# Twenty unread bf16 products among the scores of the first two batches, with their constant loaded earlier

## The diff under test

A new step, `unread`, issues a bf16 product of 96 rows, 120 columns of weights and 480 moving columns, with the constant `bcast_sb` on both sides. It writes the bank of `r_ps` that held the value tile before the last, and nothing reads it. Twenty such products stand in TensorE's order: nine between the second pair of scores of batch 0 and the next score products of batch 2, eight among the remaining scores of batch 0, one behind the first pair of scores of batch 1, and two behind its second and third pair, after the sums of batch 0. The first of them waits for the constant, for all value tiles but the last to be copied, and for the keys. The load of `bcast_sb` moves from behind the maxima of batch 1 to SyncE's order ahead of the object values' weights. The other numbers of the tables are shifted, with few changes in the order of neighbours; below are the tables of the score stretch.

```diff
-LD_BCAST = ((785,),)
-LD_HALVES = ((80,),)
-LD_SHIFT = ((600, 715),)
+LD_BCAST = ((591,),)
+LD_HALVES = ((116,),)
+LD_SHIFT = ((626, 732),)
...
-LD_WV_OBJ = ((570,),)
-LD_WV_OTH = ((559,),)
+LD_WV_OBJ = ((596,),)
+LD_WV_OTH = ((580,),)
...
-M_LOAD = ((709,), (778,), (976,), (1134,), (1299,), (1464,), (1608,), (1712,))
+M_LOAD = ((726,), (805,), (1007,), (1165,), (1330,), (1495,), (1639,), (1744,))
...
+UNREAD_AT = ((791, 795, 800, 804, 808, 812, 816, 820, 825, 842, 851, 857, 866, 870, 877, 886, 890, 897, 928, 932),)
...
 MAX_AT = (
-    (466, 489, 512, 534, 566), (592, 615, 648, 671, 696), (738, 763, 790, 817, 845), (941, 961, 981, 1016, 1054),
+    (487, 509, 532, 554, 586), (610, 632, 665, 685, 710), (763, 829, 859, 879, 899), (972, 992, 1012, 1047, 1085),
...
-MT_AT = ((689,), (742,), (957,), (1114,), (1263,), (1443,), (1589,), (1697,))
+MT_AT = ((706,), (771,), (988,), (1145,), (1294,), (1475,), (1620,), (1729,))
 SCORES = (
-    (754, 758, 772, 776, 786, 799, 803, 813, 826, 831), (840, 897, 899, 911, 915, 927, 934, 938, 946, 951),
+    (779, 783, 837, 846, 855, 864, 868, 875, 884, 888), (895, 925, 930, 944, 946, 958, 964, 970, 978, 982),
...
-DENS = ((853,), (990,), (1127,), (1307,), (1483,), (1601,), (1755,), (1858,))
+DENS = ((904,), (1021,), (1158,), (1339,), (1515,), (1632,), (1786,), (1889,))
...
+            def unread(_, i):
+
+                if i == 0:
+                    pe.wait_ge(load_in["bcast"], 16)
+                    pe.wait_ge(v_cast, NVT - 1)
+                    pe.wait_ge(k_rest, NKT)
+                bank = r_ps[0:NKEY, 1 - r_turn["value", 0, NVT - 1][0], 0:4 * NKEY]
+                nc.tensor.matmul(bank, bcast_sb[:, 0, :], bcast_sb[:, 0:4, :].rearrange("p a n -> p (a n)"), start=True, stop=True)
...
-                (V_AT, values), (Q_AT, project_q), (MAX_AT, scores_for_max), (MT_AT, transpose_max), (SCORES, scores),
+                (V_AT, values), (UNREAD_AT, unread), (Q_AT, project_q), (MAX_AT, scores_for_max), (MT_AT, transpose_max), (SCORES, scores),
```

More of the change, by code:

```diff
@@ L72 @@
 LD_TXT = ((7, 12, 16, 21),)
-LD_X = ((31,), (111,), (236,), (433,), (522,), (734,), (789,), (1085,))
+LD_X = ((31,), (126,), (236,), (454,), (543,), (751,), (812,), (1116,))
 LD_IP = ((26,),)
[L75 to L80, removed]
-LD_BCAST = ((785,),)
-LD_HALVES = ((80,),)
-LD_SHIFT = ((600, 715),)
-LD_WV = ((55,),)
-LD_WV_IP = ((329,),)
-LD_WV_OBJ = ((570,),)
-LD_WV_OTH = ((559,),)
-LD_WO = ((461,),)
-LD_BIAS = ((774,),)
@@ L90 @@
-V_STORE = ((299, 318, 437, 472, 720, 725, 739, 764, 769),)
+LD_SMALL = ((121,),)
+LD_ORDER = ((187,),)
+LD_OTH = ((136,),)
+LD_LATE = ((162,),)
+LD_IDENT = ((336,),)
+LD_DEN = ((747,),)
+LD_BCAST = ((591,),)
+LD_HALVES = ((116,),)
+LD_SHIFT = ((626, 732),)
+LD_WV = ((65,),)
+LD_WV_IP = ((360,),)
+LD_WV_OBJ = ((596,),)
+LD_WV_OTH = ((580,),)
+LD_WO = ((483,),)
+LD_BIAS = ((801,),)
+V_STORE = ((331, 349, 459, 494, 737, 742, 756, 791, 796),)
 Q_LOAD = (
-    (309, 322, 333, 346, 353, 375), (414, 420, 426, 442, 449, 484), (496, 509, 527, 539, 546, 563), (838, 844, 851, 857, 864, 870),
-    (960, 966, 987, 993, 1000, 1006), (1145, 1151, 1158, 1164, 1170, 1177), (1292, 1305, 1312, 1318, 1324, 1331),
-    (1470, 1476, 1483, 1489, 1496, 1513),
+    (340, 354, 365, 372, 378, 397), (435, 441, 448, 464, 470, 505), (518, 531, 548, 561, 567, 585), (893, 899, 906, 912, 919, 925),
+    (991, 998, 1018, 1024, 1031, 1037), (1176, 1182, 1189, 1195, 1202, 1208), (1324, 1336, 1343, 1349, 1356, 1362),
+    (1501, 1508, 1514, 1521, 1527, 1544),
@@ L95 @@
 )
 K_LOAD = (
-    (369, 382, 388, 394, 401, 407), (455, 466, 477, 490, 503, 516), (533, 552, 574, 581, 587, 594), (), (1012, 1019, 1025, 1032, 1038, 1044),
-    (), (1254, 1260, 1267, 1273, 1280, 1286), (),
+    (390, 403, 409, 416, 422, 429), (476, 488, 499, 511, 524, 537), (555, 574, 601, 607, 613, 620), (), (1044, 1050, 1056, 1063, 1069, 1076),
+    (), (1285, 1292, 1298, 1304, 1311, 1317), (),
 )
-M_LOAD = ((709,), (778,), (976,), (1134,), (1299,), (1464,), (1608,), (1712,))
+M_LOAD = ((726,), (805,), (1007,), (1165,), (1330,), (1495,), (1639,), (1744,))
@@ L101 @@
 INV_STACK = (
-    (929, 941, 949), (1051, 1066, 1074), (1198, 1212, 1219), (1369, 1381, 1394), (1540, 1582, 1589), (1669, 1684, 1691), (1830, 1836, 1843),
-    (1920, 1932, 1940),
-)
[L105 to L114, removed]
+    (959, 973, 980), (1082, 1098, 1105), (1229, 1243, 1251), (1401, 1413, 1425), (1572, 1614, 1620), (1700, 1715, 1722), (1861, 1868, 1874),
+    (1952, 1964, 1971),
+)
+V_LOAD = ((936, 987, 1013), (), (1112, 1121, 1171), (), (1407, 1432, 1441), (), (1750, 1755, 1759), ())
@@ new lines @@
+RES_LOAD = ((931,), (941,), (1436,), (1551,), (1707,), (1772,), (1894,), (2015,))
+OUT_STORE = ((1257,), (1419,), (1609,), (1734,), (1856,), (1978,), (2110,), (2138,))
+UNREAD_AT = ((791, 795, 800, 804, 808, 812, 816, 820, 825, 842, 851, 857, 866, 870, 877, 886, 890, 897, 928, 932),)
+FIRST_AT = ((65, 105, 131, 163),)
+IP_AT = ((196, 228, 260),)
+SMALL_AT = ((342,),)
+TURN_AT = ((363,),)
+LATE_AT = ((404, 422, 559),)
+V_AT = ((305, 323, 386, 458, 491, 513, 536, 614, 731),)
+Q_AT = ((276, 285, 295), (354, 366, 376), (439, 449, 477), (576, 590, 600), (655, 669, 714), (934, 949, 996), (1054, 1071, 1253), (1322, 1365, 1440))
@@ L115 @@
 MAX_AT = (
-    (466, 489, 512, 534, 566), (592, 615, 648, 671, 696), (738, 763, 790, 817, 845), (941, 961, 981, 1016, 1054),
-    (1097, 1120, 1157, 1190, 1213), (1239, 1258, 1278, 1301, 1329), (1398, 1421, 1450, 1479, 1529), (1554, 1577, 1597, 1623, 1648),
+    (487, 509, 532, 554, 586), (610, 632, 665, 685, 710), (763, 829, 859, 879, 899), (972, 992, 1012, 1047, 1085),
+    (1128, 1151, 1189, 1221, 1244), (1270, 1290, 1310, 1332, 1360), (1429, 1452, 1482, 1510, 1560), (1585, 1608, 1628, 1654, 1679),
@@ L118 @@
 )
-MT_AT = ((689,), (742,), (957,), (1114,), (1263,), (1443,), (1589,), (1697,))
+MT_AT = ((706,), (771,), (988,), (1145,), (1294,), (1475,), (1620,), (1729,))
 SCORES = (
[4 rows of a table removed]
[4 rows of a table added]
 )
-DENS = ((853,), (990,), (1127,), (1307,), (1483,), (1601,), (1755,), (1858,))
+DENS = ((904,), (1021,), (1158,), (1339,), (1515,), (1632,), (1786,), (1889,))
 NORMS = (
[4 rows of a table removed]
[4 rows of a table added]
 )
 ATTENDS = (
-    (1066, 1101, 1151), (1162, 1266, 1284), (1379, 1425, 1461), (1468, 1540, 1585), (1703, 1732, 1743), (1826, 1847, 1885),
-    (1940, 1963, 1974), (2016, 2040, 2049),
+    (1097, 1132, 1182), (1193, 1298, 1316), (1410, 1457, 1493), (1499, 1571, 1616), (1734, 1764, 1775), (1858, 1878, 1916),
+    (1971, 1995, 2006), (2047, 2071, 2081),
@@ L136 @@
 )
-O_AT = ((1175, 1198), (1343, 1362), (1512, 1558), (1627, 1655), (1783, 1805), (1908, 1923), (1999, 2059), (2074, 2086))
+O_AT = ((1206, 1230), (1374, 1394), (1543, 1589), (1658, 1687), (1815, 1836), (1939, 1954), (2030, 2090), (2105, 2118))
 LD_WK = ((7, 12, 16, 26),)
@@ L141 @@
 LD_OBJ = ((63,),)
-HI_WK = ((41, 59, 106, 140),)
-HI_TXT = ((50, 110, 114, 134),)
+HI_WK = ((50, 59, 91, 140),)
+HI_TXT = ((54, 95, 98, 134),)
 HI_WQ = ((190,),)
@@ L146 @@
 HI_WIP = ((122,),)
[L147 to L154, removed]
+HI_LATE = ((329,),)
+HI_WV = ((265,),)
+HI_WVIP = ((445,),)
+HI_WO = ((581,),)
+X_AT = ((205,), (310,), (392,), (512,), (624,), (898,), (1022,), (1287,))
+K_HIGH = ((212, 215, 218, 230, 262, 280, 372, 424, 442, 578),)
@@ L155 @@
+K_MID = ((222, 226, 277, 294, 306, 326, 380, 439, 457, 596),)
+SMALL_COPY = ((356,),)
 Q_HIGH = (
-    (256, 266, 285), (345, 361, 377), (439, 445, 469), (570, 582, 622), (681, 687, 718), (950, 956, 977), (1051, 1079, 1250),
-    (1303, 1345, 1421),
+    (288, 297, 317), (366, 382, 399), (460, 466, 489), (590, 602, 640), (699, 705, 732), (981, 987, 1008), (1082, 1110, 1281),
+    (1334, 1377, 1452),
 )
 Q_MID = (
-    (272, 291, 342), (367, 408, 414), (455, 475, 484), (614, 617, 645), (696, 707, 784), (988, 998, 1001), (1066, 1109, 1288),
@@ L161 @@
-    (1318, 1361, 1481),
-)
-MAX_HIGH = ((588,), (716,), (869,), (1085,), (1233,), (1368,), (1559,), (1671,))
-MAX_MID = ((620,), (725,), (913,), (1101,), (1248,), (1385,), (1573,), (1688,))
-MT_COPY = ((700,), (749,), (966,), (1124,), (1274,), (1454,), (1599,), (1703,))
+    (303, 323, 363), (388, 429, 436), (477, 495, 504), (631, 634, 662), (714, 725, 850), (1019, 1030, 1033), (1097, 1140, 1319),
+    (1349, 1392, 1512),
+)
+MAX_HIGH = ((608,), (730,), (919,), (1116,), (1264,), (1399,), (1590,), (1703,))
@@ L166 @@
+MAX_MID = ((637,), (741,), (942,), (1132,), (1279,), (1417,), (1604,), (1719,))
+MT_COPY = ((717,), (781,), (998,), (1156,), (1305,), (1486,), (1630,), (1734,))
 EXPS = (
[4 rows of a table removed]
-)
-DEN_COPY = ((900,), (1015,), (1152,), (1332,), (1508,), (1626,), (1780,), (1883,))
-INV_HIGH = ((923,), (1042,), (1192,), (1364,), (1535,), (1663,), (1806,), (1915,))
-INV_MID = ((937,), (1062,), (1207,), (1377,), (1550,), (1679,), (1819,), (1928,))
[4 rows of a table added]
+)
+DEN_COPY = ((929,), (1046,), (1183,), (1364,), (1540,), (1657,), (1811,), (1914,))
@@ L175 @@
```

(61 more changed lines are left out.)

## The computation

```python
q = _heads(hidden_states @ to_q_w)                       # 64 x 256 x 320
h_txt = _sdpa(q, _heads(ehs_txt @ to_k_w), _heads(ehs_txt @ to_v_w))
h_obj = _sdpa(q, _heads(ehs_obj @ to_k_object_w), _heads(ehs_obj @ to_v_object_w))
h_oth = _sdpa(q, _heads(ehs_oth @ to_k_others_w), _heads(ehs_oth @ to_v_others_w))
h_ip = _sdpa(q, _heads(ehs_ip @ to_k_ip_w), _heads(ehs_ip @ to_v_ip_w))
out = _merge(h_txt) + _merge(h_obj) + _merge(h_oth) + _merge(h_ip)
out = out @ to_out_w + to_out_b
out = out + residual
```

## Where the time went without the edit

| | |
|---|---|
| time, median of 3 runs | 222.32 us (222.16 to 223.24) |
| the profiled execution | 223.35 us |
| span of its slowest core (core 7) | 221.5 us |
| spans of the 8 cores | 216.6 to 221.5 us |
| TensorE busy (1906 products) | 193.5 us, 87% |
| VectorE busy | 144.4 us, 65% |
| ScalarE busy | 124.9 us, 56% |
| GpSimd busy | 111.2 us, 50% |
| chain that ended last | PE 43%, DMA 15%, SyncE's queue 11%, VectorE 9% |

### Its profile

How to read it: one execution, slowest core, us unless ns; L and a number is a source line. 1 busy time by engine, 2 the same in 40 slices (tenths; PEclk the granted TensorE clock), 3 DMA queues, 4 the chain that set the end, 5 groups by cost and what they waited for, 6 DMA issues and landing times.

```text
span 221.5 us, 5076 instructions; the slowest of 8 cores (216.6 to 221.5 us)
## 1 busy us (share of the span) xinstructions
PE 193.5 (87%) x1906; PEld 151.2 (68%) x1906; DVE 144.4 (65%) x263; ACT 124.9 (56%) x293; POOL 111.2 (50%) x166
## 2 busy tenths in 40 slices
PE   0669999999958497999989999999999999989884
PEld 0559988989847365666755976886787658555543
DVE  3436551267546554347978997999787975769752
ACT  3356776651544384497773894577693867721230
POOL 0003898894377213169683477526373434636260
PEclk9996999999988965699999999999999999999999
DMA  5999727999997819918953648464820370402203
GB/s 120 281 298 346 242 89 198 210 230 275 228 276 141 212 56 231 243 53 195 201 142 91 161 155 222 98 200 85 189 93 28 102 192 1 136 22 95 62 0 118
DMA packets 25215, 34.98 MB, mean 158 GB/s; under 512 B 3192, under 2 KB 21200, under 8 KB 25168
## 3 DMA queue, kind: packets, MB, share of 16 engines
q1 hardware_dynamic: 24184, 32.09, 55.3%
q10 hardware_dynamic: 1008, 2.58, 4.0%
HBM read 16.08 MB, written 3.85 MB: 90 GB/s over the span
## 4 chain that ended last, share of the span: by engine, by line
PE 43%; DMA 15%; SPq 11%; DVE 9%; POOL 7%; ACT 7%; issue 6%; ACTq 1%; POOLq 0%; DVEq 0%
PE t_ps L810 8%; PE t_ps L781 7%; PE r_ps L797 7%; DMA q_stack<-q_part 6%; DMA wip_land<-in_wk 5%; PE a_ps L745 4%; PE b_ps L770 4%; SPq L532 4%; SPq L544 3%; DVE p_sb L1043 3%; PE t_ps L823 3%; DMA v_rows<-v_tmp 2%; POOL k_blk L1071 2%; DVE m_sb L1029 2%; PE t_ps L826 2%
## 5 line engine op out<-in xcount | busy, mean ns | idle before, releaser
L1043 DVE TENSOR_TENSOR p_sb<-r_ps,p_sb 120x512 f32<-120x512 f32 x80 | 52.1, 684 | 12.8 <-PE r_ps L797 12.5
L1029 DVE TENSOR_REDUCE m_sb<-a_ps 128x8 f32<-128x616 f32 x80 | 45.9, 615 | 22.2 <-PE a_ps L745 22.0
L923 ACT ACTIVATE p_sb<-b_ps 120x512 f32<-120x512 f32 x80 | 45.7, 598 | 12.4 <-PE b_ps L770 11.9
L770 PE MATMUL b_ps<-q_stack,k_stack 108*120 108x256 bf16 x160 | 31.7, 296 | 4.8 <-DMA k_stack<-in_k_shift 2.2
L797 PE MATMUL r_ps<-inv_stack,bcast_sb 96*120 96x256 bf16 x160 | 30.8, 284 | 2.3 <-DVE p_sb L1043 2.1
L1119 POOL TENSOR_TENSOR att_lo<-t_raw,att_hi 128x256 fp32r<-128x256 f32 x24 | 17.5, 732 | 26.4 <-ACT t_raw L953 26.3
L745 PE MATMUL a_ps<-k_stack,q_stack 96*128 96x120 bf16 x320 | 25.2, 225 | 3.3 <-DVE m_sb L1032 1.6
L797 PEld LDWEIGHTS r_ps<-inv_stack,bcast_sb 96*120 96x120 bf16 x160 | 16.4, 132 | 15.5 <-DVE p_sb L1043 8.3
L770 PEld LDWEIGHTS b_ps<-q_stack,k_stack 108*120 108x120 bf16 x160 | 19.0, 142 | 10.8 <-ACT p_sb L923 4.4
L745 PEld LDWEIGHTS a_ps<-k_stack,q_stack 96*128 96x128 bf16 x320 | 20.5, 103 | 6.8 <-issue 3.3
L1063 POOL TENSOR_TENSOR x_lo<-x_sb,x_hi 128x512 fp32r<-128x512 f32 x8 | 10.5, 1317 | 28.9 <-ACT x_hi L867 28.7
(11 more groups left out here) (121 smaller groups left out, 396.9 us busy)
## 6 DMA issues: line engine op xcount, KB each, us to landing
q_stack<-q_part SPq DMA_DIRECT2D x48, 168.0 KB, 3.9
x_sb<-in_x_t SPq DMA_DIRECT2D x8, 384.0 KB, 5.5
k_stack<-k_blk SPq DMA_DIRECT2D x18, 157.5 KB, 4.6
xres<-in_x SPq DMA_DIRECT2D x8, 320.0 KB, 3.5
out<-xres SPq DMA_DIRECT2D x8, 320.0 KB, 2.3
inv_stack<-inv_part SPq DMA_DIRECT2D x24, 64.0 KB, 2.3
q_stack<-m_t SPq DMA_DIRECT2D x8, 126.0 KB
v_rows<-v_tmp SPq DMA_DIRECT2D x6, 160.0 KB, 5.2
```

The source lines that it names most:

```text
L770: last = nc.tensor.matmul(pair(b_ps, n)[:, h, :], key_slot(b, 2 * u + h), q_stack[:, i, 2 * u + h, :], start=True, stop=True)
L923: nc.scalar.activation(p_pair(n), pair(b_ps, n), ACT.Exp, scale=SCALE).then_inc(exp_done, 1)
L1029: nc.vector.tensor_reduce(dst(first, first + 1), src[:, :, :, at:at + n], AX.X, ALU.max)
L1043: nc.vector.tensor_tensor(p_pair(n), pair(r_ps, n), p_pair(n), ALU.mult).then_inc(p_done, 1)
```

## Measured

New time over old: 1.0146, so slower.

The kernel takes 225.71 us (median of 4 runs, 224.72 to 227.12) against 222.43 us before: ratio 1.0146, 95% interval 1.0084 to 1.0209, slower by about 3.3 us. The profiled execution took 227.12 us. Apart from the twenty products and the place of the constant's load, the order of the steps is the same on every engine.

The account below looks back on a forecast made before the run. Half-clock TensorE bounds the first two batches' scores. Sum products win 2.2 us, products around them about 1; late unread products cost 0.8, the load some 0.5: about 2 us less, 220.0 us, between 217.6 and 222.9 us.

Parts of the forecast that it names:

- The clock falls still, but returns sooner: TensorE, first two batches' scores: nine products can't fill idle time up to 78 us; half clock ends some microseconds earlier.
- An added product costs 0.22 us, or 0.43 us at half clock: Each of the twenty 480-column TensorE products takes that long, 4.3 to 8.6 us together.
- Most of the added work is hidden behind the transfer of batch 1's maxima and the exponentials: Sixteen or seventeen of twenty products finish before batch 1's scores, which wait until 85.7 us for that transfer.
- The sum products win 2.2 us: The forty sum products on the chain, 4.43 us at half clock, would take about 2.2 us at 2.4 GHz.
- The load costs some 0.5 us: Moving the constant's load forward into SyncE's busy issue stretch costs some 0.5 us.
- The spread of the cores bears out the size: Core 5, clock 0.982, ends at 216.6 us, core 7, 0.954, at 221.5 us: clock can give about 4.9 us.
- The strongest way to the other side: Clock stays half; sixteen products take 6.9 us, batch 0's last scores pass 85.7 us by about 4 us: 225.5 us.

## Review

### Why the prediction of 220.0 us was wrong

The forecast was about 2 us less; measured were 3.3 us more, outside the range of 217.6 to 222.9 us.

**Main cause.** Nine unread products in a row behind the second score pair, on a TensorE at half clock. On the slowest core they take 3.67 us in which no scores come, so ScalarE waits 4.2 us at a stretch (0.7 us on the slowest core before), batch 0's exponentials last 10.3 us in place of 7.4 us (means of the cores), and SyncE waits 4.2 us in place of 0.6 us before it can send batch 3's queries. With the load at its old place, taking the nine away turned a ratio of 1.0051 into 0.9928: 1.2%, about 2.8 us. In the whole change, taking them away turned 1.0146 (1.0084 to 1.0209) into 0.9991 (0.9917 to 1.0066). The second cause is the constant's load at its earlier place: alone it made the kernel slower by 0.8% (0.35 to 1.27%), about 1.8 us. Against both stands what the other eleven products win, with a mean clock of 0.978 in place of 0.960: with them alone, and the load at its old place, the kernel was 0.7% faster (0.2 to 1.25%), about 1.6 us. The sum, 2.8 + 1.8 - 1.6 = 3.0 us, is close to the 3.3 us measured, but each term is uncertain by 1 us or more. By the medians of all ten executions of each kernel the terms are 1.2, 1.3 and 0.7 us, so up to 1.5 us may be missing from the sum.

The profiled executions show where the time went (means over the cores, after against before). The first scores start 1.8 us later, which is the early load: with it alone they start 1.6 us later. From there to the end of batch 0's sums pass 14.0 us in place of 13.8 us, so the nine used up what the clock won: 12.9 us with the eleven alone, 13.8 us with all twenty (load at its old place in both). From the end of these sums to the end of the kernel pass 131.5 us in place of 130.5 us, and that part is open (below). The times put the nine ahead of the load, 1.2% against 0.8%, with intervals that overlap; these profiles put the load ahead, 1.6 us against 0.9 us. What is shown is that neither alone gives the loss of 1.5%: all twenty products with the load at its old place cost 0.5% (0.06 to 0.96%), the load alone 0.8%.

**"The clock falls still, but returns sooner": right.** In the profiled executions the fall near 75 us lasted 13.7 us on five cores before (10.2 us on two, 3.4 us on one), and 6.8 us on six of the eight cores after. The Trainium skill ("TensorE: Matmul & The Clock Gate", What's actually happening) says that the slow state is the default and that activity releases it; the trace agrees in direction: with the early load and no products half clock lasted 13.7 to 17.1 us on all eight cores, with it and all twenty products 6.8 us on six cores (10.2 and 13.7 us on the other two). But the nine were not needed for it: over the timed runs the mean clock of the cores was 0.960 before, 0.978 with twenty products and 0.978 with eleven (load at its old place in both).

**"An added product costs 0.22 us, or 0.43 us at half clock": right.** It was 0.20 and 0.41 us.

**"Most of the added work is hidden behind the transfer of batch 1's maxima and the exponentials": this step failed.** The time up to that transfer's landing was taken as free, as if only its end counted. But batch 0's scores have work hanging on them at once: ten exponentials of 0.6 us, which need a score pair every 0.6 us. Eight or nine products *in a row* stop that feed; one product *between* two pairs does not, as the pairs follow every 0.49 us with it at full clock. The traces show this wait and show it gone when the nine are moved ahead of the scores; the time didn't follow clearly, as the kernel with the nine moved took 1.0014 (0.9959 to 1.0070) of the time before, against 1.0051 with them in place. And the stacking of batch 3's queries waits for batch 0's last scores and holds up SyncE's whole row. The prediction listed neither. On the slowest core the first batch's sums began at 90.44 us, where they began at 87.20 us on the slowest core before; 1.3 us of this is the later start of the scores.

**"The sum products win 2.2 us": right on the slowest cores (4.43 us to 2.29 us), but too large as a mean.** Over the eight cores they fell from 3.9 to 2.4 us, since the clock had already returned during them on some cores.

**"The load costs some 0.5 us": over three times too small.** With the early load and no added products the kernel took about 1.8 us more (0.35 to 1.27%). Only its issue slot was counted. It stands ahead of stores of value rows in queues that are full from 60 to 70 us (share 0.97 to 1.12 in each stretch on core 7 before), and against the maxima's issue the copy of a value tile came 1.5 us later and the last transfer of stacked keys landed 1.8 us later, with batch 2's products starting 0.09 us behind that landing on all eight cores. The Trainium skill ("DMA: Bandwidth & Descriptors", Queues, rings and completion order) says that each engine takes the descriptors of a ring in order. The trace agrees: on core 0 the constant landed 7.1 us behind its issue (3.5 us at its old place on core 7), and an eighth of it, loaded early in its place, still took 5.4 to 9.6 us, so the time went to what stood ahead.

**"The spread of the cores bears out the size": the inference failed.** A core with a higher mean clock ended 4.9 us earlier, and this was taken as what the clock can give. With the nine ahead of the scores the mean clock rose most of all, from 0.960 to 0.980, and the time stayed (1.0014, 0.9959 to 1.0070).

**The strongest way to the other side** was given as 225.5 us, near the 225.71 us measured, with its second half right (batch 0's last scores are late) and its first half wrong (the clock did come back). That its number came close is luck: it has nothing for the constant's load, which alone cost 1.8 us.

**What stays open.** After the change TensorE has one more wait of 1.4 to 2.1 us near 108 us on seven of the eight cores, and a fall of the clock with it on six of them; before, four cores had that wait and three the fall. It came with the nine ahead of the scores too (all eight cores), with an eighth of the load early and no products at all (five), and with the early load and the eleven (four), but in none of the three profiles with the load alone, with the twenty products at their places and the load put back, or with eleven. Each is one execution, so this is not tied to a cause. Whether the place of the nine or their number costs the time is open as well. How much of the early load's cost is bytes and how much its slot in SyncE's row is open too: with one eighth of the bytes early the loss was 0.5% (0.05 to 0.87%).

### What to carry to other kernels

Work added to keep TensorE's clock up is best tried one piece at a time between products whose consumer is slower than both together; in a row ahead of a consumer that waits it delays that consumer by its full length, and at half clock that is twice as long (3.67 us for nine products here, 1.99 us where they ran at full clock). Before a gap is called free, list all that waits for the products behind it: here the exponentials, and a slot that SyncE's next transfers reuse. A load moved ahead is paid where the queues are full, so judge it by what stands behind it there. Where the profile shows idle time with no releaser, compare its end with the landing times of the transfers: here that names the transfer.

### What the runs showed of the hardware

A TensorE that is busy nearly all the time can stay at half clock for long: on core 7 before, it was busy 5.64 of 6 us from 78 us and 4.63 of 6 us from 84 us, with one wait of 1.36 us, and stayed at 0.50 through 90 us; on core 1 before, with no wait over 0.9 us and busy 92% of 13.7 us, it stayed there as long. After the change, on core 0, it was busy 5.75 of 6 us in that stretch and came back to 0.89 in the next. The granted clock of every core has only the two levels 1.00 and 0.50. Eleven single products of 0.20 us were enough to raise the mean clock from 0.960 to 0.978.
